# Key stacks cleared in four pieces, and a new order of statements on every engine

## The edit

Each key stack is cleared by four clears of a quarter each in place of one, and the three waits for it ask for four increments. The four clears of a stack stand at other places of VectorE's and GpSimd's lists. In the lists of all five engines the statements stand in another order, in the opening, in the loop over tiles and in the tail; what is computed, the buffers and the waits inside each statement are as before. The filler transposes (keep_busy, 34 of them in both) stand elsewhere too. The core of the diff (the tail of the attention and the start of the FFN, about 400 more lines of moved statements, is left out):

```diff
@@ -31,6 +31,7 @@
 LN_EPS = 1e-5
 RMS_EPS = 1e-6
 CHUNK = 4
+ZERO_PARTS = 4
 COPIES = 3
 PIECE = 4
...
@@ -212,41 +213,41 @@
             sp.dma_start(tmp.wkv[:, :, 0:DIM], A_wkv[:, 0:DIM].rearrange("(k p) n -> p k n", p=P)).then_inc(
                 sem.wk_loaded, 16)
             sp.dma_start(tmp.wq[:, :, :], A_wq.rearrange("(k p) n -> p k n", p=P)).then_inc(sem.wq_loaded, 16)
+            load_ctx(2)
             sp.dma_start(tmp.wkv[:, :, DIM:2 * DIM], A_wkv[:, DIM:2 * DIM].rearrange("(k p) n -> p k n", p=P)).then_inc(
                 sem.wv_loaded, 16)
+            load_x(1)
             load_ctx(1)
+            load_x(2)
             load_piece(0)
+            sp.dma_start(tmp.wo[:, :, :], A_wo.rearrange("(k p) n -> p k n", p=P)).then_inc(sem.wo_loaded, 16)
+            load_x(3)
             sp.dma_start(b.gu_scale[:, :, :], A_gus).then_inc(sem.gu_scale_loaded, 16)
-            load_x(4)
-            sp.dma_start(tmp.wo[:, :, :], A_wo.rearrange("(k p) n -> p k n", p=P)).then_inc(sem.wo_loaded, 16)
-            load_x(1)
-            load_x(2)
-            load_ctx(2)
-            load_x(3)
             spread_k_high(0)
             spread_k_low(0)
             spread_q_high(0)
             spread_q_low(0)
+            load_x(4)
             sp.dma_start(c.bout[:, :], A_bout.rearrange("(a n) -> a n", a=1).broadcast_to([P, DIM])).then_inc(
                 sem.bout_loaded, 16)
+            load_ctx(3)
             spread_q_high(1)
             spread_q_low(1)
             spread_k_high(1)
             spread_k_low(1)
             load_piece(2)
             load_piece(1)
-            load_ctx(3)
             spread_q_high(2)
             spread_q_low(2)
             spread_k_high(2)
...
@@ -297,10 +298,11 @@
                 pool.wait_ge(sem.qmul_done, n + 1)
                 pool.tensor_tensor(b.qr[:, :], b.qr[:, :], b.sines[:, :], ALU.add).then_inc(sem.qr_done, 1)
 
-            def set_zeros():
-
-                pool.memset(b.kstack[1][:, :, :, :].rearrange("p m a n -> p (m a n)").bitcast(U32), 0).then_inc(
-                    sem.kstack_set[1], 1)
+            def set_zeros(i):
+
+                words = slice(i * 2 * HEADS // 2 * P // ZERO_PARTS, (i + 1) * 2 * HEADS // 2 * P // ZERO_PARTS)
+                pool.memset(b.kstack[1][:, :, :, :].rearrange("p m a n -> p (m a n)")[:, words].bitcast(U32),
+                            0).then_inc(sem.kstack_set[1], 1)
 
 
             def value_weight_low(i):
...
@@ -330,64 +332,67 @@
             pool.affine_select(out=c.ident[:, :], in_=c.ident[:, :], compare_op=ALU.not_equal, fill=1.0, base=0,
                                pattern=[[-1, P]], channel_multiplier=1).then_inc(sem.ident_set, 1)
             pool.memset(c.rms_eps[:, :], RMS_EPS).then_inc(sem.const_set, 1)
+            set_values()
+            rstd(0)
             ctx_lo(0)
-            rstd(0)
-            set_zeros()
+            value_weight_low(0)
             rope_add_k(0)
-            value_weight_low(0)
             value_weight_low(1)
+            rope_add_q(0)
             rstd(1)
-            rope_add_q(0)
             rstd(2)
+            ctx_lo(1)
             out_weight_low(0)
             out_weight_low(1)
-            ctx_lo(1)
-            set_values()
+            set_zeros(0)
             rope_add_q(1)
+            out_weight_low(2)
             rope_add_k(1)
+            out_weight_low(3)
+            set_zeros(1)
+            set_zeros(2)
+            set_zeros(3)
             rstd(3)
...
@@ -521,109 +526,109 @@
 
 
 
+            sine_tables()
             ctx_hi(0)
-            sine_tables()
-            exponential_table()
             weight_high(K_PARTS[0])
+            x_hi(0)
             weight_high(K_PARTS[1])
             weight_high(Q_PARTS[0], SOFTMAX_SCALE)
             weight_high(Q_PARTS[1], SOFTMAX_SCALE)
             weight_high(Q_PARTS[2], SOFTMAX_SCALE)
-            x_hi(0)
             weight_high(Q_PARTS[3], SOFTMAX_SCALE)
             weight_high(V_PARTS[0])
+            weight_high(V_PARTS[1])
             k_hi(0)
+            exponential_table()
+            q_hi(0)
+            x_hi(1)
+            ctx_hi(1)
             gate_up_scales()
-            weight_high(V_PARTS[1])
-            q_hi(0)
             weight_high(O_PARTS[0])
             weight_high(O_PARTS[1])
-            ctx_hi(1)
-            x_hi(1)
             v_copy(0)
             weight_high(O_PARTS[2])
             weight_high(O_PARTS[3])
-            q_hi(1)
             exps(0, 0)
             exps(0, 1)
+            et_copy(0, 0)
+            q_hi(1)
+            exps(0, 2)
+            et_copy(0, 1)
             k_hi(1)
-            et_copy(0, 0)
...
@@ -753,10 +758,11 @@
                     dve.wait_ge(sem.turn_step[i], 6)
                     dve.tensor_scalar(r[i][:, :, :], r[i][:, :, :], -PI_IN, None, ALU.max).then_inc(sem.angles, 1)
 
-            def set_zeros():
-
-                dve.memset(b.kstack[0][:, :, :, :].rearrange("p m a n -> p (m a n)").bitcast(U32), 0).then_inc(
-                    sem.kstack_set[0], 1)
+            def set_zeros(i):
+
+                words = slice(i * 2 * HEADS // 2 * P // ZERO_PARTS, (i + 1) * 2 * HEADS // 2 * P // ZERO_PARTS)
+                dve.memset(b.kstack[0][:, :, :, :].rearrange("p m a n -> p (m a n)")[:, words].bitcast(U32),
+                           0).then_inc(sem.kstack_set[0], 1)
 
             def key_weight_low(i):
...
@@ -911,197 +917,200 @@
 
 
 
-            set_zeros()
             angles()
+            set_zeros(0)
             stats(0)
             mean_variance(0)
             normalise(0)
+            set_zeros(1)
+            set_zeros(2)
+            x_lo(0)
+            set_zeros(3)
             key_weight_low(0)
             key_weight_low(1)
             query_weight_low(0)
             query_weight_low(1)
             query_weight_low(2)
-            x_lo(0)
             query_weight_low(3)
             rope_k(0)
             stats(1)
             rope_q(0)
+            k_lo(0)
             mean_variance(1)
             stats(2)
-            k_lo(0)
             normalise(1)
+            q_lo(0)
             spread_nibbles(0)
-            q_lo(0)
-            join_signs(0)
             mean_variance(2)
             x_lo(1)
-            stats(3)
+            join_signs(0)
             rope_q(1)
-            rope_k(1)
             maxima(0, 0)
             maxima(0, 1)
+            rope_k(1)
+            maxima(0, 2)
+            maxima(0, 3)
             q_lo(1)
...
@@ -1177,7 +1186,7 @@
 
                 U = UNITS * n + u
                 if u == 0 and n < 2:
-                    pe.wait_ge(sem.kstack_set[n], 1)
+                    pe.wait_ge(sem.kstack_set[n], ZERO_PARTS)
                 if u == 0:
                     pe.wait_ge(sem.k_stacked[n % 2], k_stacked * (n // 2 + 1))
...
@@ -1236,176 +1245,176 @@
 
 
             x_transpose(0)
+            keep_busy(16)
             k_project(0)
             q_project(0, 0)
+            q_project(0, 1)
             k_transpose(0)
-            q_project(0, 1)
-            keep_busy(16)
+            keep_busy(6)
+            keep_busy(6)
             q_transpose(0)
+            keep_busy(6)
             v_project(0)
             x_transpose(1)
-            keep_busy(6)
             q_project(1, 0)
             q_project(1, 1)
-            keep_busy(6)
+            scores(0, 0)
+            scores(0, 1)
             k_project(1)
             q_transpose(1)
-            scores(0, 0)
-            scores(0, 1)
-            keep_busy(6)
...
             for t in range(1, 5):
+                x_transpose(t + 2)
+                e_transpose(t, 0)
                 values(t - 1, 6)
                 values(t - 1, 7)
-                e_transpose(t, 0)
-                x_transpose(t + 2)
+                v_project(t + 1)
+                e_transpose(t, 1)
                 scores(t, 3)
-                e_transpose(t, 1)
-                v_project(t + 1)
                 scores(t, 4)
                 out_transpose(t - 1, 0)
                 e_transpose(t, 2)
+                q_project(t + 2, 0)
                 values(t, 0)
                 values(t, 1)
-                q_project(t + 2, 0)
+                e_transpose(t, 3)
                 out_transpose(t - 1, 1)
                 scores(t, 5)
-                e_transpose(t, 3)
+                scores(t, 6)
+                e_transpose(t, 4)
+                values(t, 2)
+                values(t, 3)
                 q_project(t + 2, 1)
                 attn_transpose(t - 1)
-                values(t, 2)
-                values(t, 3)
-                scores(t, 6)
-                e_transpose(t, 4)
                 e_transpose(t, 5)
+                scores(t, 7)
+                scores(t + 1, 0)
                 k_project(t + 2)
-                q_transpose(t + 2)
-                scores(t, 7)
-                out_project(t - 1, 0)
-                scores(t + 1, 0)
                 e_transpose(t, 6)
                 values(t, 4)
```

(206 more changed lines are left out.)

186 lines of the change are left out of this document (88 added, 98 removed).

## What the kernel has to compute

```python
def _L0_xattn_ref(x, ctx, pos_map, ctx_pos_map, Wq, Wkv, Wout, bout):    # 32 heads of 16
    q = (x @ Wq).reshape(b, n, N_HEADS, HEAD_DIM)
    k, v = jnp.split(ctx @ Wkv, 2, axis=-1)
    ...
    q = apply_axial_rope(q, pos_map)
    k = apply_axial_rope(k, ctx_pos_map)
    logits = jnp.einsum('bqhd,bkhd->bhqk', q, k) * scale
    w = jax.nn.softmax(logits, axis=-1)
    attn = jnp.einsum('bhqk,bkhd->bqhd', w, v)
    ...
    return attn @ Wout + bout

def _L0_ffn_ref(x, gate_up_packed, gate_up_scales, down_packed, down_scales):
    w_gu = _dequant_fp4(gate_up_packed, gate_up_scales, GROUP_SIZE)
    w_down = _dequant_fp4(down_packed, down_scales, GROUP_SIZE)
    gate_up = jnp.einsum('bsh,oh->bso', x, w_gu)
    gate, up = (gate_up[..., :I], gate_up[..., I:])
    h = jax.nn.silu(gate) * up
    y = jnp.einsum('bsi,hi->bsh', h, w_down)
    rms = jnp.sqrt(jnp.mean(y * y, axis=-1, keepdims=True) + EPS)
    return y / rms

x = x + _L0_xattn_ref(_layernorm(x, axis=-1), ctx_1024, fside_BxSx2_0, ...)
x = x + _L0_ffn_ref(_layernorm(x, axis=-1), ...)
```

## Where the time went without the edit

| of the kernel before | |
|---|---|
| time, median of 3 runs | 341.07 us |
| profiled execution, its own time | 341.97 us |
| span of that execution on its slowest core | 340.2 us (8 cores: 337.8 to 340.2) |
| PE busy in the span | 312.0 us, 92% |
| ACT busy | 256.2 us, 75% |
| DVE busy | 245.3 us, 72% |
| POOL busy | 155.9 us, 46% |
| chain of work that ended last | PE 77%, ACT 7%, DVE 4%, DMA 4% |

### Profiler output for the unedited kernel

One profiled execution on the slowest core, in us unless ns is written; L12 is line 12 of the kernel. 1 busy time (PEld: TensorE's weight loads), 2 busy tenths in 40 slices (PEclk: granted clock), 3 DMA queues, 4 the chain that ended last, 5 costly groups with the idle time before them and its releaser, 6 DMA issues.

```text
span 340.2 us, 6159 instructions; the slowest of 8 cores (337.8 to 340.2 us)
## 1 busy us (share of the span) xinstructions
PE 312.0 (92%) x2058; PEld 253.1 (74%) x2058; DVE 245.3 (72%) x417; ACT 256.2 (75%) x585; POOL 155.9 (46%) x148
## 2 busy tenths in 40 slices
PE   0477698999999999999989999999999999999993
PEld 0256576888888888888867788888888878888872
DVE  7946566788686767979998977677775675565564
ACT  4613499999999999999989966766566765665664
POOL 2455593050322305230200868857656776556530
PEclk9997999999999999999999999999999999999999
DMA  5975245717072523355200000000000110000003
GB/s 112 288 267 155 57 131 149 162 54 212 1 204 63 139 81 98 121 171 185 56 1 3 2 0 0 0 2 1 3 0 0 61 64 0 2 1 0 1 2 123
DMA packets 14255, 25.27 MB, mean 74 GB/s; under 512 B 2064, under 2 KB 3344, under 8 KB 14096
## 3 DMA queue, kind: packets, MB, share of 16 engines
q1 hardware_dynamic: 14224, 24.88, 24.9%
HBM read 10.19 MB, written 2.10 MB: 36 GB/s over the span
## 4 chain that ended last, share of the span: by engine, by line
PE 77%; ACT 7%; DVE 4%; DMA 4%; SPq 3%; issue 2%; POOL 2%; ACTq 0%; DVEq 0%
PE et_ps L1854 9%; PE scores L1836 8%; PE scores L1837 8%; PE et_ps L1128 7%; PE misc_b L1117 6%; PE misc_a L1117 5%; PE av_ps L1209 5%; PE misc_c L1117 4%; PE misc_b L1854 4%; PE av_ps L1854 4%; PE misc_a L1836 4%; PE misc_a L1837 4%; PE scores L1187 4%; DMA x_all<-in_x 4%; ACT e L473 3%; PE misc_b L1128 3%
## 5 line engine op out<-in xcount | busy, mean ns | idle before, releaser
L473 ACT ACTIVATE e<-scores,shift 128x128 f32<-128x128 f32 x256 | 74.4, 408 | 2.1 <-DVE shift L853 1.9
L1615 POOL TENSOR_TENSOR part<-part 128x512 f32<-128x512 f32 x43 | 57.2, 1336 | 12.5 <-DVE part L1760 12.5
L1760 DVE SCALAR_TENSOR_TENSOR part<-scores,gu_scale_columns,part 128x512 f32<-128x512 f32 x58 | 43.4, 749 | 26.4 <-ACT part L1677 25.8
L1677 ACT ACTIVATE part<-scores,gu_scale_columns 128x512 f32<-128x512 f32 x58 | 40.0, 689 | 25.5 <-PE scores L1837 24.2
L853 DVE TENSOR_REDUCE shift<-scores 128x4 f32<-128x512 f32 x64 | 43.0, 684 | 13.2 <-PE scores L1187 13.2
L1836 PE MATMUL scores<-zT,w_gu 128*128 128x512 f32 x116 | 46.4, 400 | 0.5 <-DVE part L1760 0.4
L1837 PE MATMUL scores<-zT,w_gu 128*128 128x512 f32 x116 | 45.3, 390 | 0.0
L1622 POOL TENSOR_TENSOR h<-part,h 128x512 fp32r<-128x512 f32 x21 | 27.5, 1310 | 31.0 <-ACT h L1700 31.0
L482 ACT ACTIVATE et<-et_ps 128x512 f32<-128x512 f32 x64 | 38.9, 631 | 1.2 <-PE et_ps L1128 1.0
L1128 PE MATMUL et_ps<-ident,e 128*128 128x128 f32 x256 | 37.7, 275 | 1.3 <-ACT e L473 1.3
L1854 PE MATMUL et_ps<-w_dn,h 128*128 128x512 f32 x132 | 36.7, 390 | 0.0
(11 more groups left out here) (139 smaller groups left out, 643.5 us busy)
## 6 DMA issues: line engine op xcount, KB each, us to landing
kstack<-kT SPq DMA_DIRECT2D x48, 128.0 KB, 2.7
qstack<-qT SPq DMA_DIRECT2D x24, 256.0 KB, 3.5
x_all<-in_x SPq DMA_DIRECT2D x8, 256.0 KB, 7.2
out<-x_all SPq DMA_DIRECT2D x8, 256.0 KB, 2.0
dn_scale<-in_L_ffn_down_scales SPq DMA_DIRECT2D x1, 1408.0 KB, 6.1
packed<-in_L_ffn_gate_up_packed SPq DMA_DIRECT2D x5, 256.0 KB, 3.6
ctx<-in_ctx SPq DMA_DIRECT2D x8, 128.0 KB, 3.5
wkv_raw<-in_L_xattn_Wkv SPq DMA_DIRECT2D x2, 512.0 KB, 9.6
```

What stands on the lines that cost most here:

```text
L473: last = act.activation(b.e[u % 2][:, i * P:(i + 1) * P], S[u % 2][:, i * P:(i + 1) * P], ACT.Exp, bias=b.shift[u % 2][:, i:i + 1])
L1615: engine.tensor_tensor(x[:, :], x[:, :], b.part[kind][1][i % RING][:, :], ALU.add).then_inc(sem.up_added if kind else sem.gate_added, 1)
L1677: act.activation(part[:, :], bank[:, :], ACT.Copy, scale=scale).then_inc(sem.act_scaled, 1)
L1760: dve.scalar_tensor_tensor(out=part[:, :], in0=bank[:, :], scalar=scale, in1=part[:, :], op0=ALU.mult, op1=ALU.add).then_inc(sem.dve_scale ...
```

## Timing with the edit

Change in run time: -0.85%.

| | kernel before | changed kernel |
|---|---|---|
| median of the timed executions, same chip | 342.10 us (11 runs) | 339.16 us (11 runs) |
| ratio, 95% interval | | 0.9915 [0.9895, 0.9935] |
| profiled execution, its own time | 341.97 us | 339.22 us |
| span of the slowest core in it | 340.2 us | 337.4 us |
| first scores on TensorE, mean of the 8 cores | 37.82 us | 31.90 us |

The kernel is 2.9 us faster (0.85%), which is certain but small. The last two rows hold most of the story: the first scores come 5.9 us earlier, and only 2.7 us of it are left at the end of the attention.

What follows compares the result with a forecast made beforehand. TensorE was taken as full from about 60 us, so only the opening could give time: 3.2 us query's path, 1.5 value copy, 0.8 smaller gaps, less 0.5, so 5 us; 341.07 - 5.0 = 336.1 us, range 332.0 to 340.8.

Steps and rivals of the forecast that it cites:

- the full stretch: From about 60 us TensorE is busy without a gap, so time falls only by what the opening gives back.
- The loss where clearing stands beside other work: In the opening, clearing now stands beside VectorE's maxima; 0.5 us taken off the gain.
- The query's path: Opening: earlier loads of x 1 and x 2, plus filler transposes, bring the query's transpose 3 to 3.5 us earlier; 3.2 us counted.
- The value copy: Opening: GpSimd clears the value buffers first, freeing the copy for which TensorE stood 1.49 us; 1.5 us counted.
- The first scores some 6 us earlier: Opening: first scores stand ahead of tile 1's key projection, so ScalarE's exponentials begin some 6 us earlier.
- smaller gaps: Opening: a term of some 0.8 us of gain, not itemised further.
- "Little" from taking the clear away from the first normalisation: Opening: little gain expected, since projections wait for their weights and VectorE clears its own stack in between; no size given.
- The strongest way to the other side: GpSimd's four clears hold VectorE's maxima, and the full stretch gets short waits; 3 us lost beyond the gain, ending at 344 us.

Runs made afterwards that it cites:

- six pieces: The changed kernel with GpSimd's last three clearing pieces done twice, the second three behind a wait for the first: 338.64 us, ratio 0.9936 to the kernel before.

## Review

### Why the prediction was right in its direction and wrong in its size

The forecast was 5.0 us faster, 336.1 us, with 332.0 to 340.8 as its range. Measured were 339.16 us and a gain of 2.9 us (ratio 0.9915). That is inside the range, faster as forecast and within 2% as held likeliest, but the gain was two fifths smaller than forecast. The main cause of the measured outcome: an opening that gains some 5.6 us and a tail of the attention that gains 0.9, of which some 3.7 us are given back because GpSimd's last three clearing pieces (2.73 us) run against one normalisation on VectorE and hold it, so that it takes 3.38 us in place of 0.55. With these pieces made to wait until that normalisation had run, and nothing else changed, the ratio to the kernel before fell from 0.9915 to 0.9808, 3.65 us of 341. Where the mean core is named below, it is the mean of the eight cores' spans over the timed executions.

- **That the full stretch passes on what the opening gains, and that time can fall nowhere else.** The first half is right, the second is not. Both kernels take 19.35 us from tile to tile up to the tail of the attention. The kernel without the hold leads by 6.4 us at the end of the attention and by 6.5 us in the mean core's span. But TensorE was not without gaps behind the opening: from 60 to 180 us it stood 1.2 us on every core of the kernel before and 0.3 us with the new order, with or without the hold. So an estimated 0.9 us of the gain is of the tail of the attention, and some 5.6 us are of the opening; the tail's order was not put back alone.
- **The loss where clearing stands beside other work, put at 0.5 us.** This is the step that failed, a term of the sum that was mis-sized because the wrong instructions were looked at: it is 3.7 us. The prediction put the loss at the maxima, and they are not held (one that ran wholly beside the clears took 0.68 us, and 0.68 us without them). It had the 3.70 us normalisation beside the 3.51 us clear in its rows, and didn't ask which normalisation would stand beside the clears in their new place. It was that of tile 2, for which TensorE was about to wait: 3.38 us in place of 0.55 to 0.71, TensorE standing 2.2 to 2.3 us on every core. The other part is the clock: behind the stand the granted clock fell to 0.83 to 0.85 from 40 to 50 us on seven of eight cores (of its two levels, 1.2 GHz for part of the stretch), and six products took 2.63 us in place of 1.64. The one core that stood as long and kept its clock ended its attention 1.6 us ahead of a core that had been level with it. With fillers in the stand the clock stayed at 1.00, and the mean core was 1.1 us shorter (334.6 against 335.7 us); in the time of the slowest core this part isn't resolved. The stand of 2.24 us and 1.6 us of clock on seven cores of eight (1.4 us on the mean) make an estimate of 3.6 us, beside 3.77 us measured on the mean core (335.73 to 331.96 us).
- **The query's path, 3.2 us.** Too high as a term. The query's transposes came 2.1 us earlier (25.80 to 23.68 us, mean of eight cores). The prediction took its 3 to 3.5 us from one core that stood 3.29 us; four of the eight stood 1.85 us. With the order of the loads put back alone, in the kernel without the hold, the transposes came 1.0 us later and the mean core took 0.8 us more. The fillers ahead of the first projection, the other half of this term, were not tested alone.
- **The value copy, 1.5 us.** Right in its mechanism and too low. With only the clearing of the value buffers put back, in the kernel without the hold, the mean core took 2.5 us more: TensorE waits 2.0 to 2.1 us on seven of eight cores, and on two of them the six products behind the wait take 2.90 us in place of 1.6.
- **The first scores some 6 us earlier.** Right: 5.9 us. But that is a change of order as much as a gain; the key projection of tile 1 came only 3.4 us earlier (35.82 to 32.45 us). The rest of the lead came between 30 and 60 us, where TensorE had been busy 25.6 us and, without the hold, was busy 28.6 us (means of eight cores). The prediction had 2.3 us for this stretch, 1.5 for the value copy and 0.8 for smaller gaps.
- **"Little" from taking the clear away from the first normalisation, since the projections then wait for their weights.** Borne out as far as the trace goes: the first normalisation ended at 9.5 us in place of 12.7, yet the first projection started at 14.4 us in place of 13.9 (means of eight cores), behind a wait for weights that VectorE splits. No run puts the old clear back as it was. What the prediction didn't ask is what clears at that place do to GpSimd's own queue in the new order: with GpSimd's four pieces there and none late, the mean core took 3.2 us more than without the hold (331.96 to 335.14 us) and the ratio was 0.9931, since GpSimd's split of context 0 waited behind them, and with it the load of context 2 and every load behind it, which went out at 13.1 us in place of 9.2.

So the terms of gain were about right in sum for the opening (5.5 us forecast, some 5.6 us by the estimate above), though single ones were off both ways, and that they balance is luck. The tail's 0.9 us was in no term, and the term of loss was far too low (0.5 against 3.7 us). How the opening's gain divides is known only in part: the loads and the value buffers were put back one at a time, and the order of the first scores and the fillers were not put back. The strongest way to the other side was named with the right engine pair and the wrong victim: it named the maxima, where it was one normalisation near 40 us.

How the two engines come to hold each other is told by the Trainium skill, page "SBUF — State Buffer", section "Who interferes with whom": VectorE's `tensor_scalar` can enter a mode in which it uses the pair of ports that GpSimd also uses, while `tensor_reduce` never contends. The trace agrees on both: the normalisation, a `tensor_scalar`, takes 3.38 us beside the clears, and a maxima instruction, a `tensor_reduce`, takes 0.68 us beside them as it does alone.

### What to carry to other kernels

A clear is cheap only where no instruction that it can hold is about to be waited for. Before you move one, list the instructions of the other engine in its new place, and look in the trace for the kind that was stretched beside it in the old one. A wait that pins cheap work behind the one instruction it would hold costs one line; here it gave 3.65 us. What cutting the clears into pieces gives by itself no run here shows. And see what stands behind the moved work on its own engine: a queue of loads may hang on it.

### What the runs showed that I had not expected

- **A hold can outlast the instruction that began it.** The normalisation was issued at 39.06 us while GpSimd was on a subtraction (38.20 to 39.48 us) and was held through the three clears that followed, though there were three boundaries. With six pieces it ended 0.3 us after the third, where GpSimd met a semaphore wait. In the opening, against four pieces without a wait among them, it got through after two (2.03 us). So cutting a clear into four did not reliably let VectorE in between; what decides at a boundary is not settled by these runs. The same page and section of the Trainium skill say that whoever issues first has the pair "for the whole instruction"; here the hold went over several, and the measurement decides.
- **An operation with two inputs is stretched too.** Timeline of the changed kernel, core 4, join of the signs beside GpSimd's splitting of the output weights:

```profile
30.05 3.19 POOL L318 TENSOR_TENSOR wo<-wo_raw,wo 128x512 fp32r<-128x512 f32 x2
...
30.41 1.68 DVE L898 TENSOR_TENSOR packed<-packed,magnitude 128x512 uint32<-128x512 uint32 x1
```

  Alone these take 0.69 us on VectorE and 2.54 us on GpSimd; here both are longer, 1.68 and 3.19 us. No engine waited for either.
- **The slowest core hides what the mean core gains.** In the kernel before the slowest of eight is 1.1 us above their mean (339.5 against 338.4 us, over 21 executions); in the changed kernel it is 1.6 us above (337.3 against 335.7), and with the hold removed 1.0 us (332.9 against 332.0).
